# Second attention: head halves summed before the output projection, two heads projected together in three products

**Trace summary.** How to read it: one execution, slowest core, us unless ns; L and a number is a source line. 1 busy time by engine, 2 the same in 40 slices (tenths; PEclk the granted TensorE clock), 3 DMA queues, 4 the chain that set the end, 5 groups by cost and what they waited for, 6 DMA issues and landing times. The chain is left out here.

```text
span 3124.9 us, 48939 instructions
## 1 busy us (share of the span) xinstructions
PE 2774.9 (89%) x16752; PEld 2331.8 (75%) x16752; DVE 2182.8 (70%) x4083; ACT 1797.3 (58%) x3498; POOL 1578.2 (51%) x1445
## 2 busy tenths in 40 slices
PE   7999987399997999993899686899999999996998
PEld 6898876266665898883889575677777777776888
DVE  6533446388885633358887696788888888887886
ACT  4444444177774444443555353788888888884554
POOL 3211148399995411141332398576676676672332
PEclk9999999699998999996999898899999999998999
DMA  5357525644441136622000287322222222201000
GB/s 184 135 207 289 180 73 166 198 100 96 95 96 64 48 139 226 238 81 83 1 0 1 96 303 301 112 65 72 72 72 72 68 66 71 72 25 56 14 20 21
DMA packets 274179, 334.15 MB, mean 107 GB/s; under 512 B 157479, under 2 KB 201767, under 8 KB 267047
## 3 DMA queue, kind: packets, MB, share of 16 engines
q1 hardware_dynamic: 262438, 236.10, 24.9%
q0 software_dynamic: 11520, 95.24, 8.3%
HBM read 215.51 MB, written 115.74 MB: 106 GB/s over the span
## 5 line engine op out<-in xcount | busy, mean ns | idle before, releaser
L152 PE MATMUL psum<-rounded 128*128 128x512 f32 (+3 forms) x1728 | 623.1, 361 | 96.9 <-DVE x L1676 32.7
L2236 POOL TENSOR_TENSOR plain<-plain 128x512 f32<-128x512 f32 x512 | 516.6, 1041 | 250.1 <-DVE plain L2289 250.1
L153 PE MATMUL psum<-rounded 128*128 128x512 f32 (+3 forms) x1728 | 605.4, 350 | 0.0
L154 PE MATMUL psum<-rounded 128*128 128x512 f32 (+3 forms) x1728 | 604.9, 350 | 0.0
L566 DVE TENSOR_TENSOR rounded<-plain,rounded 128x512 fp32r<-128x512 f32 x272 | 187.8, 691 | 381.4 <-ACT rounded L383 374.7
L2252 ACT ACTIVATE plain<-psum,plain 128x512 f32<-128x512 f32 x512 | 353.8, 691 | 166.3 <-DVE plain L2279 165.9
L2279 DVE TENSOR_REDUCE plain<-psum 128x1 f32<-128x512 f32 x512 | 351.5, 687 | 139.3 <-PE psum L2330 126.6
L152 PEld LDWEIGHTS psum<-rounded 128*128 128x128 f32 (+1 forms) x1728 | 337.1, 195 | 137.4 <-issue 68.7
L1363 POOL TENSOR_TENSOR plain<-plain 128x256 f32<-128x256 f32 (+1 forms) x132 | 157.9, 1211 | 404.3 <-DVE plain L1580 377.3
L154 PEld LDWEIGHTS psum<-rounded 128*128 128x128 f32 (+1 forms) x1728 | 335.3, 194 | 33.7
L153 PEld LDWEIGHTS psum<-rounded 128*128 128x128 f32 (+1 forms) x1728 | 336.8, 195 | 22.4
(11 more groups left out here) (218 smaller groups left out, 5983.0 us busy)
## 6 DMA issues: line engine op xcount, KB each, us to landing
rounded<-qk_d SPq DMA_DIRECT2D x640, 64.0 KB, 2.0
qk_d<-rounded SPq DMA_DIRECT2D x40, 1024.0 KB, 4.6
rounded<-qk_d SPq DMA_DIRECT2D x256, 128.0 KB, 2.6
qk_d<-rounded SPq DMA_DIRECT2D x64, 256.0 KB
y_sorted<-plain SPq DMA_DIRECT2D x19, 512.0 KB, 3.9
plain<-x_sorted SPq DMA_DIRECT2D x18, 512.0 KB, 11.4
v_d<-rounded SPq DMA_DIRECT2D x32, 256.0 KB, 5.3
rounded<-v_d SPq DMA_DIRECT2D x64, 128.0 KB, 2.5
```

The source lines that it names most:

```text
L152: nc.tensor.matmul(out_, w_hi, v_hi, start=start, stop=False)
L153: nc.tensor.matmul(out_, w_hi, v_lo, start=False, stop=False)
L154: return nc.tensor.matmul(out_, w_lo, v_hi, start=False, stop=stop)
L2236: nc.gpsimd.tensor_tensor(pr, pr, A.r_sum[:, at:at + 1].to_broadcast([P, SEQ]), ALU.mult).then_inc(S["norm"], 1)
```

**Starting point.**

| what | value |
|---|---|
| time, median of 3 runs (lowest to highest) | 3136.15 us (3127.5 to 3137.19) |
| the profiled execution's own time / its span | 3126.86 us / 3124.9 us |
| attn_e, 1965 to 2812 us of the span | 847 us |
| in it, busy: PE / PEld / DVE / ACT / POOL | 840.0 / 664.9 / 731.3 / 688.1 / 588.2 us |
| in it, granted TensorE clock | 0.99 |
| L2236, GpSimd, normalisation, 128x512 | 512 of them, 1041 ns each |
| L2226, GpSimd, copy of one half, 64x512 | 128, 607 ns each |
| L2264, ScalarE, o1, 128x512 | 128, 598 ns each |
| L2294, VectorE, half of o2, 64x512 | 128, 673 ns each |
| L2289, VectorE, reciprocal of the row sums | 128, 160 ns each |
| L2272, VectorE, add to x, 128x512 | 16, 675 ns each |

**Task.**

```python
H, KV, DH = (16, 4, 64)
B, L, D = x.shape                      # 8, 512, 256
q = (x @ Wq).reshape(B, L, H, DH)      # k, v with KV heads, then rotary q and k
...
attn = jnp.einsum('bqkgd,bskd->bkgqs', qg, k) * scale
attn = jax.nn.softmax(attn, axis=-1)
out = jnp.einsum('bkgqs,bskd->bqkgd', attn, v).reshape(B, L, H * DH)
return out @ Wo                        # Wo is 1024 x 256
```

**Change tried.** The two halves of a head's result are added: ScalarE copies the low half out of PSUM, and VectorE adds the high half to it, into the lower or the upper 64 partitions of o_sum, as the head is even or odd. GpSimd rounds the pair's sum to o_hi and takes the remainder o_lo, between the normalisations of a later head. The output weight is held once, as wo_hi and wo_lo with two heads in 128 partitions. TensorE projects a pair of heads over eight steps: hi times wo_hi and hi times wo_lo in every even step, lo times wo_hi in every odd one. VectorE adds the result to x at other steps, and the loop has eight more steps at its end. In the stage before, one load, one rounding and one subtraction of the weight take the place of two rounds of them.

```diff
@@ -1858,7 +1858,7 @@
         class Qkv1:
             R = Layout(rounded, 0, R_ELEMS)
             F = Layout(plain, 0, F_ELEMS)
-            wo1, wo2 = R.take(H1, D), R.take(H1, D)
+            wo_hi, wo_lo = R.take(H1 // 2, D), R.take(H1 // 2, D)
...
-        WO_STEPS = (7, 17)
+        WO_STEP = 7
...
@@ -1924,17 +1924,9 @@
-            def load_wo(part):
-                heads = wo.rearrange("(h p) n -> p h n", p=D1)[:, part * H1 // 2:(part + 1) * H1 // 2]
-                for half in range(2):
-                    sp.dma_start(A.raw_o[D1 * half:D1 * (half + 1)], heads).then_inc(S["raw_o"], 16)
-
-            load_wo(0)
+            sp.dma_start(A.raw_o, wo.rearrange("(m p) n -> p m n", p=P)).then_inc(S["raw_o"], 16)
             for n in range(NG):
                 b, c = divmod(n, NGRP1)
-                if n == WO_STEPS[0] + 2:
-                    sp.wait_ge(S["wo2"], 2)
-                    load_wo(1)
...
@@ -2018,12 +2010,9 @@
                     hi(n - 1)
                 if c == 2 and b + 2 < NBATCH:
                     normalise(b + 2)
-                if n in WO_STEPS:
-                    part = WO_STEPS.index(n)
-                    heads = slice(part * H1 // 2, (part + 1) * H1 // 2)
-                    act.wait_ge(S["raw_o"], 2 * 16 * (part + 1))
-                    nc.scalar.activation(A.wo1[:, heads], A.raw_o, ACT.Copy).then_inc(S["wo1"], 1)
-                    nc.scalar.activation(A.wo2[0:D1, heads], A.raw_o[0:D1], ACT.Copy).then_inc(S["wo2"], 1)
+                if n == WO_STEP:
+                    act.wait_ge(S["raw_o"], 16)
+                    nc.scalar.activation(A.wo_hi, A.raw_o, ACT.Copy).then_inc(S["wo_hi"], 1)
...
@@ -2089,12 +2078,9 @@
-                if n - 1 in WO_STEPS:
-                    part = WO_STEPS.index(n - 1)
-                    heads = slice(part * H1 // 2, (part + 1) * H1 // 2)
-                    dve.wait_ge(S["wo1"], part + 1)
-                    nc.vector.tensor_tensor(A.wo2[D1:, heads], A.raw_o[D1:], A.wo1[D1:, heads].bitcast(F32),
-                                            ALU.subtract).then_inc(S["wo2"], 1)
+                if n == WO_STEP + 1:
+                    dve.wait_ge(S["wo_hi"], 1)
+                    nc.vector.tensor_tensor(A.wo_lo, A.raw_o, A.wo_hi.bitcast(F32), ALU.subtract)
...
@@ -2170,21 +2156,23 @@
             R = Layout(rounded, 0, R_ELEMS)
             F = Layout(plain, 0, F_ELEMS)
             NQ, NK = 8, 3
-            wo1, wo2 = R.take(H1, D), R.take(H1, D)
+            wo_hi, wo_lo = R.take(H1 // 2, D), R.take(H1 // 2, D)
             q = R.take(NQ, SEQ)
             k = R.take(NK, 2, SEQ)
             v = R.take(NK, TT, 2 * D1)
-            o1, o2 = R.take(2, SEQ), R.take(2, SEQ)
+            o_hi, o_lo = R.take(2, SEQ), R.take(2, SEQ)
             pT_hi, pT_lo = R.take(2, SEQ), R.take(2, SEQ)
             row_sum, r_sum, neg_max = F.take(3 * QT1), F.take(3 * QT1), F.take(3 * QT1)
             prob = F.take(3, QT1, SEQ)
+            o_low, o_sum = F.take(2, SEQ), F.take(2, SEQ)
             s_ps, pT_ps, o_ps = psum[:, 0:2, :], psum[:, 2:4, :], psum[:, 4:6, :]
             y_ps = psum[:, 6:8, :].rearrange("p a (t d) -> p (a t) d", d=D)
...
 
         NH1, NKV1, NG1 = NBATCH * H1, NBATCH * KV1, NBATCH * S1
-        TAIL1 = TL1 + 10
+        NPAIR1, OUT1 = NH1 // 2, 13
+        TAIL1 = TL1 + 2 + OUT1 + 3
 
         def attn1_sync(sp, S):
             A = Attn1
@@ -2218,15 +2206,17 @@
         def attn1_gpsimd(pool, S):
             A = Attn1
 
-            def o2_hi(n):
-                at = n % 2
-                pool.wait_ge(S["o1"], n + 1)
-                pool.wait_ge(S["out_h"], TT * max(n - 1, 0))
-                pool.wait_ge(S["norm"], QT1 * min(n + 3, NH1))
-                nc.gpsimd.tensor_copy(A.o2[D1:, at], A.o1[0:D1, at].bitcast(F32)).then_inc(S["o2_hi"], 1)
-                pool.wait_ge(S["o2_hi"], n + 1)
-
-            for n in range(NH1 + 2):
+            def o_hi(m):
+                pool.wait_ge(S["o_sum"], 2 * (m + 1))
+                pool.wait_ge(S["out_h"], TT * max(m - 1, 0))
+                nc.gpsimd.tensor_copy(A.o_hi[:, m % 2], A.o_sum[:, m % 2]).then_inc(S["o_hi"], 1)
+
+            def o_lo(m):
+                pool.wait_ge(S["o_hi"], m + 1)
+                nc.gpsimd.tensor_tensor(A.o_lo[:, m % 2], A.o_sum[:, m % 2], A.o_hi[:, m % 2].bitcast(F32), ALU.subtract
+                                        ).then_inc(S["o_lo"], 1)
+
+            for n in range(NH1 + 4):
                 for j in range(QT1):
                     if n < NH1:
                         if j == 0:
@@ -2235,8 +2225,10 @@
                         at = QT1 * (n % 3) + j
                         nc.gpsimd.tensor_tensor(pr, pr, A.r_sum[:, at:at + 1].to_broadcast([P, SEQ]),
                                                 ALU.mult).then_inc(S["norm"], 1)
-                if n >= 2:
-                    o2_hi(n - 2)
+                    if j == 0 and n >= 4 and n % 2 == 0:
+                        o_hi((n - 4) // 2)
+                    if j == 1 and n >= 4 and n % 2 == 0:
+                        o_lo((n - 4) // 2)
 
         def attn1_scalar(act, S):
             A = Attn1
@@ -2259,15 +2251,14 @@
                 h, i = divmod(t - 2, QT1)
                 if i == QT1 - 1 and 0 <= h < NH1:
                     act.wait_ge(S["av"], QT1 * (h + 1))
-                    act.wait_ge(S["out_h"], TT * max(h - 1, 0))
-                    act.wait_ge(S["o2_hi"], max(h - 1, 0))
-                    nc.scalar.activation(A.o1[:, h % 2], A.o_ps[:, h % 2, :], ACT.Copy).then_inc(S["o1"], 1)
+                    act.wait_ge(S["o_sum"], max(h - 1, 0))
+                    nc.scalar.activation(A.o_low[D1:, h % 2], A.o_ps[D1:, h % 2, :], ACT.Copy).then_inc(S["o_low"], 1)
 
         def attn1_vector(dve, S):
             A = Attn1
 
             def add_out(b, half):
-                dve.wait_ge(S["out_h"], TT * (H1 * b + H1 - 1) + 2 * half + 2)
+                dve.wait_ge(S["out_h"], TT * (H1 // 2 * (b + 1) - 1) + 2 * half + 2)
                 xs = x[:, b * TT + 2 * half:b * TT + 2 * half + 2, :]
                 nc.vector.tensor_tensor(xs, xs, A.y_ps[:, 2 * half:2 * half + 2, :], ALU.add).then_inc(S["x_new"], 1)
 
@@ -2287,34 +2278,40 @@
                     at = slice(QT1 * (h % 3), QT1 * (h % 3 + 1))
                     dve.wait_ge(S["prob"], QT1 * (h + 1))
                     nc.vector.reciprocal(A.r_sum[:, at], A.row_sum[:, at]).then_inc(S["r_sum"], 1)
-                h, i = divmod(t - 2, QT1)
+                h, i = divmod(t - 3, QT1)
                 if i == QT1 - 1 and 0 <= h < NH1:
-                    dve.wait_ge(S["o1"], h + 1)
-                    dve.wait_ge(S["out_h"], TT * max(h - 1, 0))
-                    nc.vector.tensor_tensor(A.o2[0:D1, h % 2], A.o_ps[0:D1, h % 2, :], A.o1[0:D1, h % 2].bitcast(F32),
-                                            ALU.subtract).then_inc(S["o2_lo"], 1)
-                b, r = divmod(g - TL1 - 8, S1)
-                if r == S1 - 2 and b >= 0:
+                    m, odd = divmod(h, 2)
+                    dve.wait_ge(S["o_low"], h + 1)
+                    dve.wait_ge(S["o_lo"], max(m - 1, 0))
+                    nc.vector.tensor_tensor(A.o_sum[D1 * odd:D1 * (odd + 1), m % 2], A.o_ps[0:D1, h % 2, :],
+                                            A.o_low[D1:, h % 2], ALU.add).then_inc(S["o_sum"], 1)
+                b, r = divmod(g - TL1 - 3 - OUT1 - 3 - 2 * QT1 * (H1 // 2 - 1), S1)
+                if r == 0 and 0 <= b < NBATCH:
                     add_out(b, 0)
-                if r == 0 and b >= 1:
-                    add_out(b - 1, 1)
+                if r == 4 and 0 <= b < NBATCH:
+                    add_out(b, 1)
 
         def attn1_tensor(pe, S):
             A = Attn1
 
-            def project_out(n, t):
-                b, h = divmod(n, H1)
+            def project_out(m, r):
+                b, h = divmod(m, H1 // 2)
+                t, lo = divmod(r, 2)
                 cols = slice(t * P, (t + 1) * P)
+                if lo:
+                    if t == 0:
+                        pe.wait_ge(S["o_lo"], m + 1)
+                    nc.tensor.matmul(A.y_ps[:, t, :], A.o_lo[:, m % 2, cols], A.wo_hi[:, h, :], start=False,
+                                     stop=h == H1 // 2 - 1, skip_group_check=True).then_inc(S["out_h"], 1)
+                    return
                 if t == 0:
-                    pe.wait_ge(S["o2_lo"], n + 1)
-                    pe.wait_ge(S["o2_hi"], n + 1)
+                    pe.wait_ge(S["o_hi"], m + 1)
                 if h == 0 and b and t % 2 == 0:
                     pe.wait_ge(S["x_new"], 2 * (b - 1) + t // 2 + 1)
-                nc.tensor.matmul(A.y_ps[:, t, :], A.o1[:, n % 2, cols], A.wo1[:, h, :],
+                nc.tensor.matmul(A.y_ps[:, t, :], A.o_hi[:, m % 2, cols], A.wo_hi[:, h, :],
                                  start=h == 0 and t % 2 == 0, stop=False, skip_group_check=True)
```

(21 more changed lines are left out.)

**Predicted.** The prediction took a loop through VectorE, 3.26 us for two steps and as long as TensorE's own work, to bound the second attention. Its terms, +6 +2 -4, gave +4 us: 3138 us, range 3112 to 3158.

**After the run.** New time over old: 1.0145, so slower.

The kernel with the change takes 3179.91 us (median of 4 runs, 3176.05 to 3183.14), against 3136.47 us for the kernel before (the three runs of its table and one more); the ratio is 1.0145, with a 95% interval from 1.0122 to 1.0167. It is slower by some 43 us. The profiled execution took 3178.21 us, with a span of 3176.5 us.

The account below looks back on a forecast made before the run.

Parts of the forecast that it names:

- TensorE alone doesn't set the pace: Second attention: 256 odd steps each losing a 0.12 us product won't return 31 us; opposite rival near 3105 us, faster 0.27.
- The loop from scores over maximum and low part to the transposes: Second attention, through VectorE and TensorE: stays at 3.26 us for two steps, 6.52 us a head.
- reciprocal and sum in one step run over by 0.15 us a head: VectorE, second attention: 0.16 and about 0.67 us behind each other overrun the step; 6.67 us a head, +6 us.
- The rival named as the strongest way to a slower time: VectorE's burst delays the maximum 0.34 us in every head: about 31 us more, 3167 us; slower was given 0.27.
- the burst: VectorE doing reciprocal and sum behind each other in one step of the second attention; forecast overrun about 0.15 us.
- a head takes 6.62 us in the kernel before: Second attention before the change: 847 us over 128 heads, the base for the forecast 6.67 us.
- GpSimd's rounding and remainder fit in: Second attention: about 0.6 and 1.0 us a pair fit beside eight normalisations of 1.04 us in 13.2 us.
- the serial end grows by 2 us: End of the second attention: copy, sum, rounding, remainder, then three products a tile, some 2 us more.
- the weight's preparation gets 4 us shorter: Stage before: two ScalarE roundings of 1.9 us and one further round of both parts go, perhaps 4 us less.

**Why the prediction was wrong.**

The forecast was 3138 us, no change, and 3179.9 us was measured, 1.45% above the kernel before (interval 1.22 to 1.67%).

The main cause of the loss is how VectorE's new sum of a head's halves stands to the partitions. It reads its second input from partitions 64 to 127, and for odd heads writes there, while the instructions around it read and write from partition 0. Such an instruction, and the next ones that go back to partition 0, start about 0.11 us later, at 0.70 to 0.72 us behind the one ahead instead of 0.60: two such starts in an even head, three in an odd one. Put alone into the kernel before, by reading one 64-row input from partition 64 instead of 0, this costs 29.8 us of loop (the time from the first to the last scores of the stage) and 0.86% of the time (3163.57 us against 3133.59). Taken out of the input of the changed kernel, with the sum already one step earlier, it gives back 23.4 us of loop: the kernel goes from 0.80% above the kernel before (3153.77 us) to level with it (3132.34 us, ratio 0.9994).

The sum's place, one step earlier or behind the reciprocal, is the other part: moving it away from the reciprocal gave back 20.3 of the 44.6 us. The changed kernel with its sum behind the reciprocal and no late start wasn't run, but an estimate can be made from the rows. The maximum starts 0.41 us (odd head) or 0.30 us (even head) after its scores would allow. With the intervals that the aligned half of o2 had behind the reciprocal in the kernel before, 0.09 and 0.57 us in place of 0.20 and 0.72 or 0.61, it would be 0.15 us in both. Of the 0.54 and 0.41 us by which the two steps with reciprocal and sum in them are longer than the other two of a head (3.80 and 3.66 against 3.25 us), 0.15 us would be left, and late starts are then 0.39 and 0.26 us, some 42 us over 128 heads.

The Trainium skill describes this, as a model, in "VectorE: DVE Perf Modes", section "Two Vector instructions with no wait between them". An instruction is held until every earlier one has finished if an input starts in another quadrant of 32 partitions than the first input that the last instruction reading that memory took from it, or its output in another than the last one written there. The traces agree at every start around the sum. With input and output shifted, the sum, the maximum behind it (output back to partition 0) and the low part (its SBUF input back at 0) are late, 0.71, 0.72 and 0.72 us (medians of the odd heads with the sum one step earlier); with the input alone shifted the sum and the low part (0.71 and 0.70); with the output alone the sum and the maximum (0.71 and 0.72).

Point by point:

- That TensorE alone doesn't set the pace, so that 256 products fewer don't give 31 us: right. The loop from scores over maximum and low part to the transposes, and on to the next scores but one, was 3.26 us before and is 3.25 us after in the pair of steps without reciprocal and sum. With one product taken out of the even steps too, the ones that still held two, that pair fell to 3.15 us and the loop only from 896.0 to 882.0 us; the kernel took 3162.80 us, still 1.04% above the kernel before.
- That reciprocal and sum in one step run over by 0.15 us a head, 6.67 us in all and +6 us for the stage: this step failed. The overrun was 0.54 us in an odd head and 0.41 us in an even one. A head took 7.05 or 6.92 us, from 6.66 before, and the first to last scores 44.6 us more. The sum was priced by its duration (0.67 us, as the instruction that it replaced), and a duration doesn't hold the late start ahead of it and behind it; with aligned operands the estimate above gives the forecast's 0.15 us. The rival named as the strongest way to a slower time, a maximum delayed by 0.34 us in every head, 31 us in all, had the delay but not its cause, and was still too small.
- That the burst, reciprocal and sum behind each other in one step, matters at all: it does, and more so together with the late starts. In the kernel before, the half of o2 put behind the reciprocal cost 6.3 us from first to last scores; in the kernel after, moving the sum away from the reciprocal gave back 20.3 us.
- That a head takes 6.62 us in the kernel before: 0.04 too small, because the window of 847 us left out the ends of the stage; from first to last scores it is 851.4 us over 511 steps, 1.666 us each.
- That GpSimd's rounding and remainder fit in: right. They took 0.61 and 1.29 us a pair, the remainder longer than the 1.0 us taken for it, and with the remainder left out the time from first to last scores was 896.3 us against 896.0.
- That the serial end grows by 2 us: it grew by 3.2 us, of which 2.2 went when the remainder was left out.
- That the weight's preparation gets 4 us shorter: 1.5 us, measured from that stage's first transposes to the first scores. ScalarE had 1.9 us for the one rounding left; VectorE's one subtraction over 128 partitions took 3.2 us, where two over 64 had taken 3.0 us each.

A version without any late start, with the shift into the upper partitions done by another engine for odd heads as well, wasn't tried. Even heads at 6.52 us in the run where ScalarE moved the low half, against 6.66 us before, show that the idea of three products isn't worthless.

**What to carry to other kernels.**

On VectorE look at the starts and not at the durations: here an instruction of 0.67 us cost 0.60 in a row of its like and 0.71 with an unaligned operand, and the next ones paid as well. Where VectorE lies in a loop with TensorE, let ScalarE move a half between partition ranges, as it did here for the input of the sum, or keep all starts at one partition. Before counting on products saved, trace the loop that orders the steps: a product off that loop gave almost nothing here (3.25 us for the undisturbed pair of steps against 3.26), and two late starts of 0.11 us on it were paid in full, 0.23 us in each of 128 heads.

**What the runs showed of the hardware.**

A start at another partition than the one ahead costs about 0.11 us on VectorE, behind a long instruction as behind a short one: the low part behind the maximum 0.72 instead of 0.61 us, the sum behind the reciprocal, itself 0.17 us long, 0.20 us, where the aligned half of o2 stood 0.09 us behind it. The late instructions all had 512 columns; other lengths weren't measured. ScalarE moved 64 rows from partitions 64 to 127 down to 0 to 63 at no cost: its copy took 595 ns with the shift and without it. And a releaser named by the profile for a wait can be wrong: GpSimd was named for 98.7 us of waits, and making its work shorter by 1.29 us a pair of heads changed nothing from first to last scores (896.3 us against 896.0).
